# Repeating the combine weights of a mixture-of-experts FFN by transfers through DRAM, and four FFN units of each half ahead of the loop

## What was changed

The combine weights of a half are transposed into 16 rows, copied to SBUF and stored to DRAM. For each unit, one or two transfers (one for each expert in the tile) then read an expert's row and write it to all of that expert's partitions, into a ring of three buffers (CR). `weigh` reads them there and not from PSUM. The job CB and what it needed (a memset, the 0/1 matrix, the split of the weights into a high and a low part) go. The ring of tile weights has four buffers, GpSimd splits one tile more during attention (from batch 2 on), four units of each half come first, and the slots of `up`, `weigh`, `down` and CT are moved.

```diff
@@
 CH = NB * G
 FT = E * F // P
 UL = 3
-WR = 3
+WR = 4
+CR = 3
 GUC = 2 * DC * P
...
@@
         h_all = p_flat[:, (2 + UL) * TH:(3 + UL) * TH]
         hh = q_flat[:, 0:2 * TH].rearrange("p (s n) -> p s n", s=2)
         hl = q_flat[:, 2 * TH:4 * TH].rearrange("p (s n) -> p s n", s=2)
-        c2 = sb("c2", [P, NB, 2, E], F32R)
-        pick_n = sb("pick_n", [2 * E, FT * P], U8)
-
-        pick_r = w_t[:, 0:FT * P]
-        cwT = w_t[:, FT * P:FT * P + NT]
+        comb_t = sb("comb_t", [E, NT])
+        c_rep = w_t[:, 0:CR * TH].bitcast(F32).rearrange("p (s n) -> p s n", s=CR)
         zero = sb("zero", [P, 1])
...
@@
                 else:
                     NORM_SLOT[b] = G * b + k
-        ROUTE = {"SC": (48, 73), "SN": (49, 75), "best": (51, 76), "weights": (53, 77), "CT": (55, 78)}
+        ROUTE = {"SC": (48, 73), "SN": (49, 75), "best": (51, 76), "weights": (53, 77), "CT": (55, 79)}
         for k in ("SC", "SN", "CT"):
             for h in range(NQ):
                 AT_SLOT[k, h] = ROUTE[k][h]
...
@@
         LASTN = {t: max(n for n, (u, _) in enumerate(ORDER) if u == t) for t in range(FT)}
-        UP_SLOT = {0: 64, 1: 66, 2: 70, 3: 74, 4: 76, 5: 78}
-        CB_SLOT = {0: 65, 1: 69, 2: 71, 3: 79}
-        DOWN_SLOT = {0: 68, 1: 71, 2: 76}
-        SLOTS = 82
-        for n, s in CB_SLOT.items():
-            AT_SLOT["CB", n] = s
+        UP_SLOT = {0: 64, 1: 66, 2: 70, 3: 74, 4: 77, 5: 80, 6: 81}
+        WEIGH_SLOT = {0: 66, 1: 70, 2: 74, 3: 77, 4: 83}
+        DOWN_SLOT = {0: 68, 1: 72, 2: 76, 3: 78}
+        SLOTS = 84
         LATER = sorted(AT_SLOT, key=lambda j: AT_SLOT[j])
-        LATER += [("CB", n) for n in range(len(CB_SLOT), len(ORDER))]
         JOBS = PHASE_A + LATER
         NA = len(PHASE_A)
         jn = {j: n for n, j in enumerate(JOBS)}
...
@@
             sp.dma_start(c_sb[:, TPH:NB, :], ctx_in[TPH:NB].rearrange("b p d -> p b d")).then_inc(d_ctx, 16)
             sp.dma_start(wo_n[:], Wo.rearrange("(o p) d -> p o d", p=P)).then_inc(d_wo, 16)
             sp.dma_start(rw_n[:], Rw.rearrange("(c p) e -> p c e", p=P)).then_inc(d_rw, 16)
-            sp.dma_start(pick_n[:], pick).then_inc(d_pick, 16)
             for r in range(R):
                 copy_near(r)
             sp.wait_ge(far_hi, 2)
...
@@
                         sp.dma_start(raw_gu[:, s, m, :, at:at + f1 - f0],
                                      W[e, :, f0:f1].rearrange("(c p) f -> p c f", p=P)).then_inc(d_raw[s], 16)
                 sp.dma_start(raw_d[:, s], Dw.rearrange("e f d -> (e f) d")[t * P:(t + 1) * P]).then_inc(d_raw[s], 16)
+
+            def repeat_weights(n):
+
+                t, h = ORDER[n]
+                if t == 0:
+                    sp.wait_ge(*emptied(("CT", h)))
+                    sp.dma_start(comb_d[:, half(h)], comb_t[:, half(h)]).then_inc(d_comb[h], 16)
+                    sp.wait_ge(d_comb[h], 16)
+                if n >= CR:
+                    sp.wait_ge(rep_used, n - CR + 1)
+                for e, f0, f1, at in pieces(t):
+                    sp.dma_start(c_rep[at:at + f1 - f0, n % CR],
+                                 comb_d[e:e + 1, half(h)].to_broadcast([f1 - f0, TH])).then_inc(d_rep[n % CR], 16)
+
+            for t in range(2 * WR):
+                load_tile(t)
+            for n in range(len(ORDER)):
+                if 2 * WR <= n < FT:
+                    load_tile(n)
+                repeat_weights(n)
             for y in range(NB // 2):
                 sp.wait_ge(fin_ok, y + 1)
                 sp.dma_start(out[2 * y:2 * y + 2].rearrange("b p d -> p b d"), x_sb[:, 2 * y:2 * y + 2]).then_inc(d_out, 16)
             sp.wait_ge(d_out, 16 * (NB // 2))
+
+        rep_count = []
+        for n in range(len(ORDER)):
+            rep_count.append(16 * len(pieces(ORDER[n][0])) + (rep_count[n - CR] if n >= CR else 0))
         raw_count = []
         for t in range(FT):
...
@@
                 if b == 1:
                     pool.memset(rw[0][:].bitcast(F32), 0.0)
                     pool.memset(rw[1][:].bitcast(F32), 0.0).then_inc(pool_init, 1)
-                    pool.wait_ge(job_done, jn["q", 1, 1] + 1)
-                    step(pool.memset(w_t[:, 0:FT * P + NT].bitcast(F32), 0.0))
-                    pool.wait_ge(d_pick, 16)
-                    pool.tensor_copy(pick_r[0:2 * E], pick_n[:]).then_inc(pick_ok, 1)
                 if b + 2 < NB:
                     add_bias(b + 2)
-                if b in (3, 4, 5):
-                    split_weights(b - 3)
+                if b in (2, 3, 4, 5):
+                    split_weights(b - 2)
                 inverse_deviation(NQ + b, b, 1)
                 if b in (TPH, NB - 1):
...
@@
                     t = slice(j[1] * TPH, (j[1] + 1) * TPH)
                     ins = nc.vector.tensor_copy(sn[:, t], ps[:, 0:TPH * E].rearrange("p (b e) -> p b e", b=TPH))
                 elif k == "CT":
-                    ins = nc.vector.tensor_copy(cwT[0:2 * E, half(j[1])], ps[0:2 * E, :])
+                    ins = nc.vector.tensor_copy(comb_t[:, half(j[1])], ps[0:E, :])
                 ins.then_inc(job_lo, 1)
                 if k == "WO":
                     ve.wait_ge(*emptied(j))
...
@@
                     own(nc.vector.tensor_tensor(cb[:, t4], cb[:, t4], w[:, t4].unsqueeze(2).to_broadcast([P, TPH, E]),
                                                 ALU.mult))
                 settle()
-                own(nc.vector.tensor_tensor(comb[:, t4], cb1[:, t4], cb2[:, t4], ALU.add))
-                own(nc.vector.tensor_tensor(c2[:, t4, 0], cb1[:, t4], cb2[:, t4], ALU.add))
-                settle()
-                nc.vector.tensor_tensor(c2[:, t4, 1], comb[:, t4], c2[:, t4, 0].bitcast(F32), ALU.subtract).then_inc(c2_ok, 1)
+                nc.vector.tensor_tensor(comb[:, t4], cb1[:, t4], cb2[:, t4], ALU.add).then_inc(comb_ok, 1)
             def gated(n):
...
@@
                 if n == 0:
                     ve.wait_ge(pv_done, 2 * NB)
                 if n >= UL:
-                    ve.wait_ge(job_lo, ln["CB", n - UL] + 1)
+                    ve.wait_ge(rep_used, n - UL + 1)
                 nc.vector.tensor_tensor(h_su[:, n % UL], act_g[:, n % 2], bank[1][:], ALU.mult).then_inc(u_free, 1)
             def weigh(n):
-                j = ("CB", n)
                 ve.wait_ge(u_free, n + 1)
-                ve.wait_ge(job_done, jn[j] + 1)
+                ve.wait_ge(d_rep[n % CR], rep_count[n])
                 if n:
                     ve.wait_ge(h_ok, n)
-                nc.vector.tensor_tensor(h_all, h_su[:, n % UL], jbank(j)[:], ALU.mult).then_inc(job_lo, 1)
-                ve.wait_ge(*emptied(j))
+                nc.vector.tensor_tensor(h_all, h_su[:, n % UL], c_rep[:, n % CR], ALU.mult).then_inc(rep_used, 1)
+                ve.wait_ge(rep_used, n + 1)
                 if n >= 2:
                     ve.wait_ge(y_done, 2 * (n - 1))
                 own(nc.vector.tensor_copy(hh[:, n % 2], h_all))
...
@@
                     settle()
                     nc.vector.tensor_tensor(rw[1][:, :, 0:E], rw_n[:], rw[0][:, :, 0:E].bitcast(F32), ALU.subtract).then_inc(rw_ok, 1)
                 for j in takes_at(s):
-                    if j[0] == "CB":
-                        weigh(j[1])
-                    elif j[0] != "MT":
+                    if j[0] != "MT":
                         take(j)
+                for n, at in WEIGH_SLOT.items():
+                    if s == at:
+                        weigh(n)
                 for n in ahead(s):
                     row_max(n)
                     if n % G == G - 1:
...
@@
                     for t in range(TPH):
                         ins = nc.tensor.transpose(ps[:, t * E:(t + 1) * E], s16[0:E, toks(j[1] * TPH + t)], ident[0:E, 0:E])
                 elif k == "CT":
-                    pe.wait_ge(c2_ok, j[1] + 1)
+                    pe.wait_ge(comb_ok, j[1] + 1)
                     for t in range(TPH):
-                        ins = nc.tensor.transpose(ps[0:2 * E, toks(t)],
-                                                  c2[:, j[1] * TPH + t].rearrange("p a e -> p (a e)").bitcast(F32), ident)
-                elif k == "CB":
-                    t, h = ORDER[j[1]]
-                    pe.wait_ge(*emptied(("CT", h)))
-                    pe.wait_ge(pick_ok, 1)
-                    ins = mm(ps[:], pick_r[:, t * P:(t + 1) * P], cwT[:, half(h)], True, True)
+                        ins = nc.tensor.transpose(ps[0:E, toks(t)], comb[:, j[1] * TPH + t], ident)
                 ins.then_inc(job_done, 1)
             for j in PHASE_A[:NA - 1]:
...
@@
                     if s == at:
                         down(n)
             for n in range(len(DOWN_SLOT), len(ORDER)):
-                if n + 1 < len(ORDER) and n + 1 not in CB_SLOT:
-                    job(("CB", n + 1))
                 if n + UL < len(ORDER):
                     up(n + UL)
                 down(n)
```

(15 more changed lines are left out.)

## What the kernel has to compute

```python
# x, ctx: (8, 128, 256); 32 query heads, 8 key/value groups, head size 8; 16 experts, F = 96, top 2
x = x + tanh(g_xattn) * attention(layernorm(x), ctx, masks, Wq, bq, Wk, bk, Wv, bv, Wo, bo)
y = layernorm(x)
probs = softmax(y @ router_w)                    # over 16 experts
w, idx = top_k(probs, 2); w = w / sum(w)
combine = einsum('btk,btke->bte', w, one_hot(idx, 16))
g = einsum('btd,edf->ebtf', y, gate_w)
u = einsum('btd,edf->ebtf', y, up_w)
h = silu(g) * u                                  # every expert for every token
expert_out = einsum('ebtf,efd->ebtd', h, down_w)
x = x + tanh(g_ffn) * einsum('ebtd,bte->btd', expert_out, combine)
```

## The kernel as it stood

| what | before |
|---|---|
| measured time, median of 3 runs | 259.82 us (259.51 to 259.97) |
| profiled execution, its own time | 257.8 us |
| its span in the profile | 256.0 us |
| TensorE busy, and mean granted clock | 228.1 us (89%), 0.973 of full speed |
| VectorE, ScalarE, GpSimd busy | 174.8, 93.8, 98.3 us |
| chain that ended last: TensorE, VectorE, transfers | 76%, 13%, 3% |
| 205 to 210 us, in the FFN loop: TensorE, VectorE, GpSimd busy of 5 us | 5.00, 3.81, 3.27 us |
| 235 to 240 us, in the FFN loop: the same | 5.00, 2.98, 0.00 us |
| an `up` of 12 products, 128x512 each, its gate and up together | 2.92 us |
| VectorE's work between 198.71 and 200.90 us, both ends of a `weigh` (copy, subtract) | 0.75 and 1.41 us |

### One profiled run, no edit

One profiled execution on the slowest core, in us unless ns is written; L12 is line 12 of the kernel. 1 busy time (PEld: TensorE's weight loads), 2 busy tenths in 40 slices (PEclk: granted clock), 3 DMA queues, 4 the chain that ended last, 5 costly groups with the idle time before them and its releaser, 6 DMA issues.

```text
span 256.0 us, 3715 instructions
## 1 busy us (share of the span) xinstructions
PE 228.1 (89%) x1243; PEld 163.0 (64%) x1243; DVE 174.8 (68%) x358; ACT 93.8 (37%) x175; POOL 98.3 (38%) x131
## 2 busy tenths in 40 slices
PE   0679698999989999999588899799999999999993
PEld 0653364466545555555335787688888888888882
DVE  2659678658797677858921775698665766676565
ACT  2554248746656574747376221001010101011000
POOL 5355514400836193811711022229742563362000
PEclk9995589999999999999999999999999999999999
DMA  7571600007740002020020000003402220000004
GB/s 211 69 229 41 155 15 23 0 10 170 162 94 1 3 0 61 3 63 0 12 53 0 0 4 0 0 0 85 102 16 50 61 42 22 0 0 0 3 0 164
DMA packets 22418, 12.31 MB, mean 48 GB/s; under 512 B 14816, under 2 KB 21568, under 8 KB 22400
## 3 DMA queue, kind: packets, MB, share of 16 engines
q1 hardware_dynamic: 22096, 11.86, 19.4%
q10 hardware_dynamic: 304, 0.22, 0.4%
HBM read 7.91 MB, written 1.05 MB: 35 GB/s over the span
## 4 chain that ended last, share of the span: by engine, by line
PE 76%; DVE 13%; SPq 3%; DMA 3%; issue 2%; ACT 2%; DVEq 0%
PE bank L989 70%; DVE mneg L849 2%; DMA mqk_u<-in_mask_SxS_bc 2%; PE bank L1046 2%; PE bank L1050 2%; SPq L374 1%; PE bank L1029 1%; DVE x_sb L982 1%; DVE cb L895 1%; DMA q<-q 1%; DVE w L891 1%; PE bank L1055 1%; DVE xT L715 1%; DVE rw L953 1%; PE bank L1063 1%
## 5 line engine op out<-in xcount | busy, mean ns | idle before, releaser
L989 PE MATMUL bank<-xT,cT 128*128 128x512 f32 x288 | 70.5, 394 | 0.0
L989 PEld LDWEIGHTS bank<-xT,cT 128*128 128x128 f32 x288 | 53.7, 188 | 12.1 <-issue 0.8
L849 DVE TENSOR_REDUCE mneg<-bank 128x4 f32<-128x512 f32 x64 | 43.2, 685 | 13.8 <-PE bank L989 12.6
L668 ACT ACTIVATE pT<-bank 128x512 f32<-128x512 f32 x64 | 38.2, 599 | 23.6 <-PE bank L989 22.7
L655 ACT ACTIVATE pT<-bank 128x512 f32<-128x512 f32 x24 | 14.3, 597 | 81.1 <-PE bank L989 81.1
L989 PEld LDWEIGHTS bank<-w_d,q 128*128 128x128 f32 x288 | 37.4, 190 | 2.8 <-issue 1.3
L989 PE MATMUL bank<-w_d,q 128*128 128x256 f32 x288 | 38.3, 282 | 0.8 <-DVE q L927 0.8
L989 PE MATMUL bank<-q,kz 112*128 112x512 f32 x64 | 38.2, 598 | 0.0
L989 PE MATMUL bank<-kz,q 96*128 96x512 f32 x64 | 28.3, 452 | 3.3 <-DMA q<-q 1.9
L912 DVE TENSOR_TENSOR pT<-pT,bank 128x512 f32<-128x512 f32 x24 | 16.4, 683 | 18.5 <-PE bank L989 18.5
L921 DVE TENSOR_TENSOR pT<-pT,bank 128x512 f32<-128x512 f32 x24 | 16.5, 686 | 16.3 <-PE bank L989 16.0
(11 more groups left out here) (131 smaller groups left out, 291.9 us busy)
## 6 DMA issues: line engine op xcount, KB each, us to landing
padf<-in_L_ffn_down_w SPq DMA_DIRECT2D x12, 128.0 KB, 2.3
c_sb<-in_ctx SPq DMA_DIRECT2D x2, 512.0 KB, 6.5
q<-cT SPq DMA_DIRECT2D x8, 128.0 KB, 2.7
out<-x_sb SPq DMA_DIRECT2D x4, 256.0 KB, 2.4
q<-xn SPq DMA_DIRECT2D x8, 96.0 KB, 2.2
c_sb<-in_L_ffn_gate_w SPq DMA_DIRECT2D x8, 96.0 KB, 2.1
c_sb<-in_L_ffn_up_w SPq DMA_DIRECT2D x8, 96.0 KB, 2.1
x_sb<-in_x SPq DMA_DIRECT2D x2, 256.0 KB, 3.6
```

The source lines that it names most:

```text
L668: nc.scalar.activation(pT[:, i // 4, i % 4, :], bank[2 + s % 2][:], ACT.Exp, scale=SCALE).then_inc(p_done, 1)
L849: nc.vector.tensor_reduce(mneg[:, r, 4 * hf:4 * hf + 4], bank[SQ_BANK[n % 3]][:].rearrange("p (g k) -> p g k", g=4), X, ALU.max, negate=Tr ...
L989: return nc.tensor.matmul(dst, a, b, start=start, stop=stop, skip_group_check=True)
```

## On the chip

Run time went down by 2.7%.

The kernel after takes 252.63 us (median of 4 runs, 251.85 to 253.03), the kernel before 259.89 us beside it (259.51 to 260.48). The ratio is 0.9731, with a 95% interval of 0.9690 to 0.9771: faster by 2.7%, or 7.3 us. The forecast was 254.0 us, with a range of 252.3 to 257.0.

A forecast was written before the change was run, and what follows sets the result against it. The prediction took TensorE to bound the FFN loop, at 4.41 us a unit. From 259.8 us it took 5.5 (products) and 0.8 (end) and added 0.5 (wait for the DMA chain): 254.0 us, range 252.3 to 257.0.

The forecast's parts named there:

- Products and end: FFN loop and its end: removing 24 repeating products saves 5.5 us; weighing the last units earlier saves about 0.8 us.
- The DMA chain: Half 1: copy, store, wait, repeat; issue about 6.5 us after copy, VectorE 1.8; three ups (8.3) hide it, 0.5 wait allowed.
- The repeats in the loop: FFN loop: each repeat has more than two units, over 8 us, to land.
- VectorE's multiplication by the weights: FFN loop: may slow down by GpSimd's traffic at no cost, since VectorE idles over a microsecond per unit.
- The wait at CT of half 1: Middle: TensorE's 1.65 us wait for combine weights stays about as is; an added down (1.66) offsets weighing unit 3 (some 1.8).
- what GpSimd got to do: The extra weight split moves to a stretch where GpSimd is idle; no time was added for it.
- The rival that was named: FFN loop: repeats reading one DRAM row land late, each of 20 units waits 0.5 us, about 264 us; slower given 0.07.

## Afterwards

### Why the prediction was right, and where it was off

The forecast was 254.0 us and the measured time 252.63; the direction and most of the size hold, but a term was missing and three were mis-sized. Terms that were too high and a term that was missing offset each other in part, so the closeness of the number is partly luck.

**The main cause: the repeating products leave TensorE's stream.** TensorE bounds the FFN loop, and its unit went from 4.41 to 4.18 us. With one product of the same shape put back into each of the 20 units of the loop, waited for by nobody, the kernel went from 252.63 to 255.48 us and the unit to 4.40 us. The new order alone, with the products kept, took 259.81 us, the same as before.

**Products and end, sized too high.** The forecast took 24 products at 0.23 us (5.5 us) and 0.8 us for the waits ahead of the last two downs. These overlap: a product that stands where TensorE waits for VectorE costs nothing. From the router's job CT of half 1 (the transposes of the combine weights) to the last down, with the same order of work, the kernel with products took 85.67 us and the kernel after 81.32. Of these 4.35 us, 3.05 are the sixteen units of the loop (70.61 and 67.56 us), 0.95 the last four downs (5.96 and 5.01 us, and still 5.01 with the products put back), and 0.35 the way to the first down. The stretch between the CT jobs of the two halves gave 0.79 us, of which 0.32 is a longer fall of TensorE's clock in the kernel with products. That is 4.8 us where the forecast, 5.5 + 0.8 - 0.5, had 5.8.

**The DMA chain, sized too high.** The forecast had 6.5 us from VectorE's copy to the landed repeat and 0.5 us of wait. With the chain in the open (three units of each half first, ring of four) it took 5.0 us from the store's issue to VectorE's use of the weights, and 2.0 us more until the down started, where the forecast had 1.8. With two ups to hide it, it cost TensorE 2.25 us. From the first up to the first down it was 7.97 us there, and 8.40 us (164.23 to 172.63) in the kernel after, where three ups fill it without a recorded wait. So that the time of three ups and that of the chain are about even was right, and the 0.5 us of wait did not come.

**The repeats in the loop, not always in time.** The forecast gave each repeat over 8 us to land. In the kernel after three came late and VectorE waited 1.29, 1.06 and 1.91 us for them, all in the part of the loop where SyncE still loads tiles ahead of repeats. TensorE felt it once, for 0.30 us. VectorE's multiplication by the weights took 0.80 us on average for 0.68 before, at no cost to TensorE that a row shows, as forecast.

**The wait at CT of half 1, right.** The forecast left it as it was, since one more down ahead of it would be met by a weighing in the router's chain; it went from 1.65 to 1.53 us.

**The term that was missing: GpSimd's memset and copy.** The forecast counted what GpSimd got to do and not what it lost. In attention, VectorE's small copies had stood still beside that memset and the copy behind it, on the way to transposes that TensorE waited for. Timeline of the kernel before:

```profile
68.51 2.23 POOL L538 MEMSET w_t<- 128x2560 f32 x1
...
69.78 0.99 DVE L859 CAST mt<-mneg 128x32 fp32r<-128x32 f32 x1
...
70.92 1.44 DVE L953 CAST rw<-rw_n 128x32 fp32r<-128x32 f32 x1
...
73.45 0.65 PE L1046 MATMUL bank<-cst,mt 128*112 128x128 f32 x4 [1.19 <-DVE xT L715]
```

In the kernel after the same two casts took 0.18 and 0.17 us and TensorE didn't wait. With exactly this work put back the wait was 1.12 us again, CT of half 0 started 1.16 us later (126.75 for 125.59) than in the kernel with a product put back into each unit, whose TensorE was at the same place at 67.8 us, and the time was 254.56 us for 252.63 (1.5 us by the ratios to before). With about the same work put back in four shorter instructions the time was 252.75 us and TensorE didn't wait. The Trainium skill, SBUF — State Buffer, section "SBUF: two separate sides", says that GpSimd and some VectorE instructions take turns on one shared pair of ports, each holding it for a whole instruction. By that rule, the trace with the work put back agrees: VectorE's casts, begun beside the memset and the copy, ended 0.04 us after them (71.10 for 71.06 and 72.68 for 72.64 us).

Against the profile with products and the same order, the kernel after started CT of half 0 2.12 us earlier. About 1.2 us of it are the memset and the copy. 0.39 us are a shorter wait for VectorE at that job (2.33 to 1.94 us): with products, VectorE splits the combine weights in two more instructions there, which end 0.40 us after the weights are ready (126.94 for 126.54 us). The other 0.56 us were there at 67 us already (67.26 for 67.82), 0.51 of them by 43 us. The granted clock was 0.62 from 30 to 35 us in the kernel after and 0.50 in the one with products. They are not put down to the change.

So of the 7.3 us between these two profiles some 6.4 are the change's (4.8, 1.2 and 0.4), where the forecast had 5.8, and 0.9 us lie where the granted clock differed (0.56 and 0.32). Whether the medians hold the same 0.9 us is not shown.

**The rival that was named.** Repeats landing too late for the loop would have given 264 us. In the kernel after VectorE waited 4.3 us for them in all and TensorE only 0.30 us once. But the danger was real: with ring and lead of three tiles the same transfers took 260.60 us, no faster than before, because the repeats stood in SyncE's queue behind tile loads that waited for a buffer. With the ring of four put back and the lead still three it took 254.76 us. So the ring of four, with the loads placed for it, is worth near 6 us here and the fourth leading unit 2.1 us, though lead and ring without the transfers are worth nothing.

### What to carry to other kernels

A matmul that only moves data costs its stream time wherever its engine is the bound, and nothing where it fills a wait; count it stretch by stretch, not times its number. Moving it to transfers asks for work to hide the chain (store, wait, repeat and VectorE's use took 7.0 us here) and for a queue in which no other transfer's wait stands ahead of it. And look at what the removed setup work had been blocking: a memset and a copy far from the hot loop cost over a microsecond, and about the same work in four shorter instructions cost nothing.

### What the runs showed of the hardware

- Repeating one DRAM row of 2 KB to up to 96 partitions took somewhat longer than a plain load of the size: 128 KB of repeat landed 2.9 us after issue in the median, 128 KB of down weights 2.2 us. 256 KB in two transfers were in use 3.45 us after the first was issued. A store of 32 KB to DRAM let its waiting queue go on after 1.55 us.
- Beside GpSimd's one long memset VectorE's cast of 0.18 us took 0.96 us, and TensorE waited 1.12 us; about the same amount of memory work in four shorter instructions stretched one cast to 0.82 us and delayed TensorE not at all.
- The same kernel falls into two groups by its time, and mostly by TensorE's clock: of 23 executions of before, five at a mean granted clock of 0.986 took 257.3 to 257.8 us, and those at 0.964 to 0.977 took 259.05 to 260.9 but for one of 257.7. In the profiles the clock fell near 127 us, after a wait of TensorE of 1.94 us in three kernels (the kernel after, the one with the memset in four pieces, the one with three units first and a ring of four) and of 2.33 us with the products kept; after the same waits it stayed at 1.00 in four others (2.33 us in before, 1.94 us with a product or the whole memset put back and with a ring of three). What decides it stays open.
